# Masked queries and own-row scalings on ScalarE in 128x128 pieces instead of GpSimd, with new planner constants

## The chip, the cores and the metric

The kernel runs on all 8 cores of one Trainium2 chip, each core with its own program and no traffic between cores. The metric is the device time of the slowest core in microseconds. The median of three runs is 237.58 us (235.85 to 238.2).

## What is computed

Two transformer blocks in float32 on an input of 4 sequences, 1024 positions and 128 features. Every sub-block is followed by a residual sum and a normalisation over the features:

```
x = layernorm(x + attention0(x))   # 8 heads of 128, 2 key/value groups through a 32-wide latent, causal
x = layernorm(x + int8_ffn(x))     # rows and weights rounded to 127 steps, one 128x128 product
x = layernorm(x + attention1(x))   # 16 heads of 8, rotary positions, causal
x = layernorm(x + ternary_ffn(x))  # 128 -> 512 -> gelu -> 128 with weights rounded to -1, 0, 1
```

Layer 1's heads are only 8 features wide, so 4 heads (a unit, `HU = 4`) share one 32-row block of the keys, and the queries of one head are told apart by a mask: of the rotated queries, every row that does not belong to head j of its unit is multiplied by 0. Layer 0 and the int8 step are made for all 8 row tiles of a sequence on both cores that share it; of layer 1 each core makes only its own tile of each of the 4 pairs of tiles. The own tile is picked without a branch: x2 of the two tiles of a pair is multiplied by a flag (1 or 0 per core) each, and the two are added. These are the "own rows".

## The kernel before

Positions go in pairs of tiles (256 rows, `PAIRS = 4`); for layer 1 a pair is a slot s from 0 to 3. The attention is worked in 12 groups: 8 of layer 0 (pair by key/value group) and 4 of layer 1, one for each slot. Within a group three kinds of steps run:

- max steps: TensorE makes scores of queries by keys (L801) into a ring of three banks, VectorE takes the row maxima (L1258 with the causal mask, L1261 without). `split` turns the maxima of a batch into a high and a low part, TensorE transposes them (round `X`), ScalarE copies them out (L840), and SP copies them into rows of `queries` (L621).
- exp steps: TensorE makes the transposed scores with the maxima subtracted (L817) into a ring of two banks, ScalarE makes the exponential (L856); GpSimd zeroes the masked triangle (L970) where there is one.
- values steps: TensorE multiplies the exponentials by the values and sums them (L757, L764).

Between the groups lies a tail for each pair: `scale` and `Y` finish layer 0's attention, `norm1`, `QX`, `FF` and `norm2` the int8 step. Then layer 1 starts: `XT` transposes x2, `KS`, `QS` and `V1` project it, VectorE multiplies by the rotary tables, GpSimd adds (`rot`, L1016), ScalarE makes the high part (`hi`, L924), VectorE the low part (`lo`, L1219). GpSimd makes the masked queries of the high part and then of the low part (`heads_hi`, `heads`, L1026: one product of 128x512 each, the 128 query columns against the four head masks). SP waits for `heads_done` and issues 24 copies for the slot (L634, L635), after which max steps of that slot can run. `own` (L1007, L1009) makes the own rows on GpSimd, which are added much later, in `Z`. A finished slot goes through `A1`, `Z`, `norm3`, `XT3`, `H` (gelu), `O` and `norm4`.

Each engine has its instructions in one fixed order. A planner in the program (`engine_orders`) writes it before anything runs: it plays the steps through in time with a cost per engine (`COST`), puts the most urgent ready step next, and urgency is the longest chain of work that hangs on a step plus a bonus by name (`BONUS`, `EARLY`). `CHAIN` is what a step inherits from its successor of the same kind. The planned times play no part on the chip: there each engine takes its list in order and stands at every wait until it is met. `KEEP_WARM` puts matmuls without use (L781) ahead of named rounds. ScalarE's list holds exponentials, copies out of PSUM, `hi`, and the `take` of a finished group's sums (L863); SP's list holds the copies of maxima and the copies of queries and keys, one after the other.

## Time and profile before

| | |
|---|---|
| median of 3 runs | 237.58 us (235.85 to 238.2) |
| profiled execution | 234.29 us, span of its slowest core (3) 232.6 us; the other cores 230.5 to 232.3 |
| TensorE busy | 216.9 us (93%) |
| VectorE busy | 168.0 us (72%) |
| ScalarE busy | 127.9 us (55%) |
| GpSimd busy | 88.0 us (38%) |
| TensorE's granted clock, mean by core | 0.984 to 0.999 |

The span is from the first to the last instruction of the slowest core. A matmul counts as busy from its start to a modelled end, also while it stands in the pipeline. In the rows, PE is TensorE, DVE VectorE, ACT ScalarE, POOL GpSimd, SP SyncE (SPq its queue of issues); L1026 is line 1026 of the kernel; tensors are named output <- inputs, buffer numbers left out. In a timeline, neighbouring instructions of one kind are merged into one line with their count, and the bracket tells how long the engine was idle before and what ended it.

### The profile page before, as it was taken

The page shows a single profiled execution, that of the slowest core. Times are in us where ns is not written, and L with a number is a line of the kernel's source. Part 1 is how long each engine was busy: PE and PEld are TensorE (multiplying, and loading weights), DVE is VectorE, ACT ScalarE, POOL GpSimd, SP SyncE. Part 2 cuts the span into 40 slices and gives each one's busy share as a digit, 9 for nine tenths or more (in the row PEclk, how much of TensorE's full clock was granted, in tenths as well). Part 3 has the DMA queues.
Part 4 walks back from the last instruction along what each step waited for, and adds up shares of the span by engine and source line. Part 5 has one row for each costly group of instructions (what it writes and reads, how often), then busy time and mean ns, then how long its engine had stood idle before and what let it go on. Part 6 is the DMA issues. An engine that isn't in the chain of part 4 may idle for free.

```text
span 232.6 us, 5723 instructions; the slowest of 8 cores (230.5 to 232.6 us)
## 1 busy us (share of the span) xinstructions
PE 216.9 (93%) x1998; PEld 133.4 (57%) x1998; DVE 168.0 (72%) x555; ACT 127.9 (55%) x254; POOL 88.0 (38%) x146
## 2 busy tenths in 40 slices
PE   7987898899989999989999999999999999999882
PEld 4555465556547655665575456668556666555641
DVE  0399997678889999999889839998539986210531
ACT  2333547354654475445546545766476777788721
POOL 7200202977944753345245225426531111130331
PEclk9999999799999999999999999999999999999998
DMA  7940059220000003220232122100032100000000
GB/s 193 262 42 3 3 166 253 71 70 4 4 0 3 13 8 81 58 65 16 58 80 64 50 60 71 28 4 0 11 86 69 47 4 5 1 3 0 14 24 11
DMA packets 9932, 11.65 MB, mean 50 GB/s; under 512 B 2466, under 2 KB 7458, under 8 KB 9762
## 3 DMA queue, kind: packets, MB, share of 16 engines
q1 hardware_dynamic: 9808, 11.06, 18.4%
q0 software_dynamic: 96, 0.23, 0.7%
q8 instruction: 16, 0.26, 0.5%
q14 instruction: 12, 0.10, 0.1%
HBM read 4.59 MB, written 0.26 MB: 21 GB/s over the span
## 4 chain that ended last, share of the span: by engine, by line
PE 75%; DVE 8%; issue 6%; SPq 4%; ACT 3%; DMA 1%; POOL 0%; POOLq 0%; DVEq 0%; ACTq 0%
PE ps_s L801 16%; PE ps_st L817 16%; PE ps_acc L764 13%; PE ps_acc L757 9%; SPq L608 3%; PE ps_pt L781 3%; DVE scratch L1258 2%; PE ps_pt L714 2%; PE ps_pt L699 2%; PE ps_st L771 2%; PE ps_pt L718 1%; PE ps_pt L740 1%; PE ps_pt L745 1%; PE ps_pt L656 1%; ACT L844 1%
## 5 line engine op out<-in xcount | busy, mean ns | idle before, releaser
L856 ACT ACTIVATE probs<-ps_st 128x512 f32<-128x512 f32 x152 | 84.7, 595 | 49.9 <-PE ps_st L817 49.4
L1258 DVE CUSTOM_DVE_ANT_0 scratch<-ps_s,causal 128x256 bf16<-128x256 f32 (+3 forms) x128 | 63.6, 517 | 8.4 <-PE ps_s L801 7.1
L970 POOL TENSOR_SCALAR_AFFINE_SELECT probs<-probs 128x512 f32<-128x512 f32 (+1 forms) x40 | 22.1, 555 | 86.8 <-ACT probs L856 86.3
L1261 DVE TENSOR_REDUCE mx<-ps_s 128x1 f32<-128x512 f32 x64 | 43.9, 686 | 11.6 <-PE ps_s L801 11.1
L801 PE MATMUL ps_s<-KT,queries 96*128 96x512 f32 (+2 forms) x96 | 32.9, 416 | 3.3 <-DVE mx L1258 2.3
L817 PE MATMUL ps_st<-queries,KF 102*128 102x512 f32 x80 | 33.1, 447 | 1.4 <-ACT probs L856 1.3
L801 PE MATMUL ps_s<-KF,queries 100*128 100x512 f32 (+1 forms) x96 | 33.1, 397 | 0.1
L817 PE MATMUL ps_st<-queries,KT 98*128 98x512 f32 x72 | 26.5, 417 | 1.2 <-DMA queries<-mrow 1.2
L757 PE MATMUL ps_acc<-probs,V 128*9 128x128 f32 x640 | 24.6, 274 | 0.3 <-issue 0.3
L801 PEld LDWEIGHTS ps_s<-KT,queries 96*128 96x128 f32 x96 | 16.6, 194 | 13.5 <-issue 5.3
L764 PE MATMUL ps_acc<-probs,V 128*32 128x256 f32 (+1 forms) x320 | 22.4, 371 | 0.0
L764 PE MATMUL ps_acc<-probs,ones 128*32 128x256 f32 (+1 forms) x320 | 22.1, 368 | 0.0
L801 PEld LDWEIGHTS ps_s<-KF,queries 100*128 100x128 f32 x96 | 16.6, 189 | 9.6 <-DVE mx L1258 3.7
L817 PEld LDWEIGHTS ps_st<-queries,KF 102*128 102x128 f32 x80 | 14.5, 189 | 10.3 <-ACT probs L856 6.6
L757 PEld LDWEIGHTS ps_acc<-probs,V 128*9 128x9 f32 x640 | 13.7, 90 | 10.3 <-issue 7.5
L817 PEld LDWEIGHTS ps_st<-queries,KT 98*128 98x128 f32 x72 | 13.1, 193 | 5.7 <-ACT probs L856 2.5
L1001 POOL TENSOR_TENSOR OT<-OT,inverse 128x256 f32<-128x256 f32 x16 | 11.4, 733 | 12.8 <-ACT inverse L911 12.6
L994 POOL TENSOR_SCALAR var<-mv 128x2 f32<-128x2 f32 (+1 forms) x16 | 3.9, 241 | 27.6 <-DVE mv L1069 27.6
L764 PEld LDWEIGHTS ps_acc<-probs,ones 128*32 128x32 f32 x320 | 10.6, 113 | 5.7 <-issue 0.4
L863 ACT ACTIVATE OT<-ps_acc 128x512 f32<-128x512 f32 x12 | 7.2, 598 | 12.0 <-PE ps_acc L764 10.2
L781 PE MATMUL ps_pt<-causal,ident_b 128*128 128x512 bf16 x46 | 12.8, 382 | 0.6 <-DVE queries L1103 0.3
L764 PEld LDWEIGHTS ps_acc<-probs,V 128*32 128x32 f32 x320 | 7.3, 109 | 10.1 <-issue 7.7
(144 smaller groups left out, 290.5 us busy)
## 6 DMA issues: line engine op xcount, KB each, us to landing
queries<-QHLm SPq DMA_DIRECT2D x48, 64.0 KB, 2.0
queries<-QHL SPq DMA_DIRECT2D x24, 64.0 KB, 2.8
KF<-QHL SPq DMA_DIRECT2D x48, 32.0 KB, 1.9
rope<-rope_in SPq DMA_DIRECT2D x1, 1024.0 KB, 8.6
packB<-packB_in SPq DMA_DIRECT2D x1, 965.0 KB, 7.4
xT<-xT_in SPq DMA_DIRECT2D x2, 256.0 KB, 4.5
xr<-xr_in SPq DMA_DIRECT2D x1, 512.0 KB, 13.6
packB<-packB_in SPq DMA_DIRECT2D x1, 512.0 KB, 5.4
```

The source lines that it names most:

```text
L608: sp.dma_start(raw(dst), raw(src[rows, g, :].rearrange("p (c n) -> p c n", n=PAIR))).then_inc(qt_in[g][j], 16)
L757: last = pe.matmul(acc[BLOCK * j:BLOCK * j + HD1 + 1, P * u:P * u + P], V1[:, i, HU * u + j, :], pr[:, P * j:P * j + P], start=(u == 0 and ...
L764: last = pe.matmul(acc[BLOCK * j:BLOCK * j + LAT, at + n0:at + n0 + n], w, pr[:, n * k:n * k + n], start=(u is not None and i == 0 and at ...
L781: pe.matmul(bank(*a)[:, :], ident_b[:, :], causal0[:, 0:256].bitcast(BF16), start=True, stop=True)
L801: pe.matmul(ps_s[m % S_RING][:, 0:wide], q, k, start=True, stop=True).then_inc(s_full, 1)
L817: pe.matmul(out[:, :], k, q, start=True, stop=True).then_inc(st_full, 1)
L856: act.activation(probs[:, e % PROBS_RING, :], ps_st[e % ST_RING][:, :], ACT.Exp, scale=SCALE[GROUPS[E_STEPS[e][0]][0]]).then_inc(st_free, 1)
L863: act.activation(OT[:, G % 2, :], ps_acc[G % ACC_RING][:, :], ACT.Copy).then_inc(acc_free, 1)
L970: return pool.affine_select(out=view, in_=view, compare_op=ALU.is_ge, fill=0.0, base=0, pattern=[[0, heads], [1, P]], channel_multiplier=-1)
L1001: pool.tensor_tensor(half, half, inverse[:, G % 2, :], ALU.mult).then_inc(refined, 1)
L1258: dve.tensor_tensor_reduce(out=scratch[:, m % 2, 0:w], in0=src, in1=(causal0, causal1)[l][:, 512 - w:512], scale=1.0, scalar=LOWEST, op0=A ...
L1261: dve.reduce_max(dst, src, axis=AX.X).then_inc(s_free, 1)
```

## The change

The two masked products of each slot move from GpSimd to ScalarE, each as four copies of 128x128 with one scale per row (a column of the head mask); each piece counts on `heads_done`, so the waits on it count in eights. The two scalings of the own rows move to ScalarE in the same way, two pieces for each slot; GpSimd keeps the sum of the two and waits for `half_done`. As `halves` is one buffer, ScalarE waits before it for GpSimd's sum of the slot before. The planner's costs follow the move; some other costs, one `CHAIN` entry, one bonus and several `EARLY` entries change, and three warming matmuls are taken out and three put in elsewhere.

```diff
-CHAIN = {"exp": 600, "values": 400, "max": 700}
+CHAIN = {"exp": 600, "values": 200, "max": 700}
...
 KEEP_WARM = {
-    "F 11": 3, "Z 3": 1, "XT3 3": 10, "H (3, 0)": 1, "Y 0": 4, "H (3, 1)": 1, "XT3 1": 2, "X 4": 5, "FF 0": 1, "FF 2": 1, "O 0": 2, "A1 1": 6,
-    "F 9": 2, "X 0": 1, "QX 2": 2, "XT 1": 1, "QX 0": 3,
+    "F 11": 3, "Z 3": 1, "XT3 3": 10, "H (3, 0)": 1, "Y 0": 4, "H (3, 1)": 1, "XT3 1": 2, "X 4": 5, "O 0": 2, "A1 1": 6, "F 9": 2, "X 0": 1,
+    "QX 2": 2, "QX 0": 3, "X 3": 1, "F 10": 2,
 }
...
-    "scale": (('act', 800), ('pool', 1200), ('dve', 480)), "Y": (('pe', 870), ('dve', 1150), ('pool', 910)),
+    "scale": (('act', 800), ('pool', 1200), ('dve', 600)), "Y": (('pe', 870), ('dve', 1150), ('pool', 910)),
...
-    "A1": (('pe', 137), ('act', 160)), "Z": (('pe', 220), ('dve', 592), ('pool', 740)), "XT3": (('pe', 110), ('act', 160)),
-    "O": (('pe', 870), ('dve', 740), ('pool', 740)), "own": (('pool', 720),), "rot": (('pool', 855),), "hi": (('act', 462),),
-    "lo": (('dve', 645),), "heads": (('pool', 600),), "heads_hi": (('pool', 1250),), "gelu": (('act', 1350),), "exp_back": (('act', 2025),),
-    "split": (('dve', 480),), "norm1": (('dve', 2304),), "norm2": (('dve', 260),), "norm3": (('dve', 260), ('pool', 420)),
+    "A1": (('pe', 137), ('act', 160)), "Z": (('pe', 220), ('dve', 592), ('pool', 740)), "XT3": (('pe', 110), ('act', 96)),
+    "O": (('pe', 870), ('dve', 740), ('pool', 740)), "own": (('act', 500), ('pool', 460)), "rot": (('pool', 855),), "hi": (('act', 554),),
+    "lo": (('dve', 645),), "heads": (('act', 950),), "heads_hi": (('act', 950),), "gelu": (('act', 1350),), "exp_back": (('act', 2025),),
+    "split": (('dve', 480),), "norm1": (('dve', 2304),), "norm2": (('dve', 260),), "norm3": (('dve', 286), ('pool', 420)),
...
-        "own": lambda: [p("norm2", arg)], "rot": lambda: [r("KS", arg), r("QS", arg)] + ([p("lo", arg - 1)] if arg else []),
+        "own": lambda: [p("norm2", arg)] + ([p("own", arg - 1)] if arg else []), "rot": lambda: [r("KS", arg), r("QS", arg)] + ([p("lo", arg - 1)] if arg else []),
...
-    "SUM": -5000, "gelu": 10000, "QX": 60000, "A1": -23000, "XT3": 40000, "own": -10000, "rot": 60000, "take": 40000, "Q": 12000, "hi": 0,
+    "SUM": -5000, "gelu": 10000, "QX": 60000, "A1": -23000, "XT3": 40000, "own": -10000, "rot": 60000, "take": 40000, "Q": 12000, "hi": 5000,
...
-    "values 10": -1000, "max 9": 3000, "KS 1": -1000, "A1 2": 20000, "QS 3": 3000, "ternary (0, 0)": 3000, "exp 3": 1000, "norm2 0": 20000,
-    "rot 2": 8000, "XT 1": 3000, "Q (0, 0)": -300, "FF 3": 60000, "heads 1": -20000, "QS (2, 0)": -20000, "QS 0": 1000, "FF 0": 8000,
-    "XT 2": 300, "split 7": 3000, "KS 0": -8000, "norm4 2": -300,
+    "values 10": -1000, "max 9": 3000, "KS 1": -1000, "A1 2": 20000, "QS 3": 3000, "exp 3": 1000, "norm2 0": 20000, "rot 2": 8000,
+    "XT 1": 3000, "Q (0, 0)": -300, "FF 3": 60000, "heads 1": -20000, "QS (2, 0)": -20000, "QS 0": 1000, "FF 0": 8000, "XT 2": 300,
+    "split 7": 3000, "KS 0": -8000, "norm4 2": -300, "QD (0, 0, 0)": 8000, "rot 0": -60000, "lo 1": 300, "Q (1, 2)": 3000, "X 1": 1000,
+    "O 2": 3000,
...
                 elif name == "QS":
...
-                    sp.wait_ge(heads_done, s + 1)
+                    sp.wait_ge(heads_done, 2 * HU * (s + 1))
...
+                elif a[0] in ("heads_hi", "heads"):
+
+                    s = a[1]
+                    act.wait_ge(krot_lo, s + 1)
+                    if s:
+                        for u in range(UNITS1):
+                            act.wait_ge(qk_in[s - 1][u], 16 * 6)
+                    dst, src = (QHm, KH) if a[0] == "heads_hi" else (QLm, KL)
+                    for j in range(HU):
+                        act.activation(dst[:, j, :], raw(src[:, s % 2, PAIR:]), ACT.Copy, scale=parts["heads"][:, j:j + 1]).then_inc(heads_done, 1)
+                elif a[0] == "own":
+
+                    s = a[1]
+                    act.wait_ge(x2_done, s + 1)
+                    if s:
+                        act.wait_ge(xo_done, s)
+                    for t in range(2):
+                        act.activation(halves[:, t, :], x2[:, s % 2, t, :], ACT.Copy, scale=parts["flag"][:, t:t + 1]).then_inc(half_done, 1)
...
-                        act.wait_ge(heads_done, s - 1)
+                        act.wait_ge(heads_done, 2 * HU * (s - 1))
...
                 elif kind == "part" and a[0] == "own":
 
                     s = a[1]
-                    pool.wait_ge(x2_done, s + 1)
-                    for t in range(2):
-                        last = pool.tensor_scalar(halves[:, t, :], x2[:, s % 2, t, :], parts["flag"][:, t:t + 1], None, ALU.mult)
-                    then(last)
+                    pool.wait_ge(half_done, 2 * s + 2)
                     then(pool.tensor_tensor(xo[:, s, :], halves[:, 0, :], halves[:, 1, :], ALU.add))
...
-                elif kind == "part" and a[0] in ("heads_hi", "heads"):
-
-                    s = a[1]
-                    pool.wait_ge(krot_lo, s + 1)
-                    if s:
-                        for u in range(UNITS1):
-                            pool.wait_ge(qk_in[s - 1][u], 16 * 6)
-                    keep = parts["heads"].unsqueeze(2).to_broadcast([P, HU, P])
-                    dst, src = (QHm, KH) if a[0] == "heads_hi" else (QLm, KL)
-                    then(pool.tensor_tensor(dst[:, :, :], src[:, s % 2, PAIR:].unsqueeze(1).to_broadcast([P, HU, P]), keep, ALU.mult))
-                    if a[0] == "heads":
-                        pool.sem_inc(heads_done, 1)
```

## Rows read from the trace of the kernel before

**Rows 1.** Busy time by stretch: bounds in us, each engine's busy us, granted clock.

```profile
core 3: us, PE busy (x) PEld busy (x) DVE busy (x) ACT busy (x) POOL busy (x), PEclk, DMA share, GB/s
...
70.00:130.00 60.00, 58.83 (x536) 37.11 (x535) 56.24 (x186) 32.07 (x67) 28.30 (x43) 1.00 0.17 43
...
130.00:140.00 10.00, 9.93 (x113) 5.28 (x112) 5.34 (x20) 5.32 (x12) 1.79 (x4) 1.00 0.27 70
...
160.00:173.00 13.00, 12.59 (x153) 7.64 (x153) 5.97 (x21) 8.16 (x18) 6.81 (x11) 1.00 0.13 33
```

**Rows 2.** Waits: who for whom, total us, times, longest.

```profile
ACT probs L856 <- PE ps_st L817: 49.4, 65, 2.9
...
POOL QHLm L1026 <- DVE QHL L1219: 4.1, 2, 3.1
```

**Rows 3.** Timeline of VectorE, slot 3: start, length in us, idle before.

```profile
163.06 0.55 DVE L1219 TENSOR_TENSOR QHL<-krot,QHL 128x384 fp32r<-128x384 f32 x1
...
173.34 0.69 DVE L1261 TENSOR_REDUCE mx<-ps_s 128x1 f32<-128x512 f32 x1 [2.91 <-PE ps_s L801]
```

**Rows 4.** Timeline of GpSimd, the masked products.

```profile
83.63 2.16 POOL L1026 TENSOR_TENSOR QHLm<-QHL,packB 128x512 fp32r<-128x512 f32 x2 [3.08 <-DVE QHL L1219]
...
106.22 2.17 POOL L1026 TENSOR_TENSOR QHLm<-QHL,packB 128x512 fp32r<-128x512 f32 x2
...
126.88 2.24 POOL L1026 TENSOR_TENSOR QHLm<-QHL,packB 128x512 fp32r<-128x512 f32 x2
...
165.78 1.04 POOL L1026 TENSOR_TENSOR QHLm<-QHL,packB 128x512 fp32r<-128x512 f32 x1
```

**Rows 5.** Groups by line, GpSimd: count, busy us, mean ns, idle before.

```profile
L1026 POOL TENSOR_TENSOR QHLm<-QHL,packB 128x512 fp32r<-128x512 f32 x8 | 8.4, 1052 | 4.4 <-DVE QHL L1219 4.1
...
L1007 POOL TENSOR_SCALAR halves<-x,packB 128x128 f32<-128x128 f32 x8 | 4.8, 610 | 0.2 <-DVE x L1077 0.2
```

**Rows 6.** Timeline of VectorE, two operations alone and under GpSimd's.

```profile
42.43 0.42 DVE L1194 SCALAR_TENSOR_TENSOR aT<-OT 128x256 f32<-128x256 f32 x1
...
43.02 0.17 DVE L1186 TENSOR_TENSOR nms<-nm,nms 128x8 fp32r<-128x8 f32 x1
...
106.50 0.78 DVE L1186 TENSOR_TENSOR nms<-nm,nms 128x8 fp32r<-128x8 f32 x1
...
127.39 0.82 DVE L1194 SCALAR_TENSOR_TENSOR aT<-OT 128x256 f32<-128x256 f32 x1
```

**Rows 7.** Groups by line and shape, ScalarE: pieces of several widths.

```profile
L856 ACT ACTIVATE probs<-ps_st 128x512 f32<-128x512 f32 x152 | 84.7, 595 | 49.9 <-PE ps_st L817 49.4
...
L909 ACT ACTIVATE inverse<-OT 128x256 f32<-128x256 f32 x8 | 3.3, 412 | 0.1
...
L924 ACT ACTIVATE QHL<-krot 128x384 fp32r<-128x384 f32 x4 | 2.1, 527 | 2.4 <-POOL krot L1016 2.4
...
L840 ACT ACTIVATE xT<-ps_pt 128x128 f32<-128x128 f32 x8 | 2.2, 276 | 6.1 <-PE ps_pt L733 3.5 <-PE ps_pt L727 2.4
...
L903 ACT ACTIVATE QHL<-ps_pt,packB 128x128 f32<-128x128 f32 x4 | 1.5, 368 | 0.9 <-PE ps_pt L740 0.6
```

**Rows 8.** Timeline of ScalarE, single steps.

```profile
46.05 0.27 ACT L840 ACTIVATE mrow<-ps_pt 16x128 fp32r<-16x128 f32 x1
...
160.77 1.09 ACT L856 ACTIVATE probs<-ps_st 128x512 f32<-128x512 f32 x2 [1.41 <-PE ps_st L817]
...
163.69 0.27 ACT L840 ACTIVATE mrow<-ps_pt 32x128 fp32r<-32x128 f32 x1 [0.59 <-PE ps_pt L689]
...
164.50 0.60 ACT L863 ACTIVATE OT<-ps_acc 128x512 f32<-128x512 f32 x1 [0.54 <-PE ps_acc L757]
```

**Rows 9.** Chain that ended last: four warming matmuls.

```profile
52.76 0.88 PE ps_pt L781 x4
```

**Rows 10.** Timeline of VectorE, idle stretch between 133 and 137.

```profile
136.68 0.69 DVE L1261 TENSOR_REDUCE mx<-ps_s 128x1 f32<-128x512 f32 x1 [3.35 <-PE ps_s L801]
```

**Rows 11.** Timeline of SyncE's queue, the next copies of maxima.

```profile
49.34 10.99 SPq L621 DMA_DIRECT2D queries<-mrow  x4
```

More of the change, by code:

```diff
@@ L544, in two_blocks @@
         krot_hi, krot_lo = sem("krot_hi"), sem("krot_lo")
-        xo_done = sem("xo_done")
+        xo_done, half_done = sem("xo_done"), sem("half_done")
         stats_ready, rstd_ready = sem("stats_ready"), sem("rstd_ready")
```

## The prediction

> **What bounds the kernel now.** I read the busy time by stretch first [rows 1]. TensorE looks full everywhere (58.83 of 60 us from 70 to 130), but a matmul that stands waiting in the pipeline counts as busy, so that column decides little. The reader is to look at VectorE beside it: 56.24 of 60 us from 70 to 130. It makes the row maxima back to back there and is the bound. From 130 to 140 it works 5.34 us of 10, from 160 to 173 only 5.97 of 13: there something else ends last. ScalarE has 32.07 of 60 and GpSimd 28.30 of 60: neither is a bound, but ScalarE is the fuller one.
>
> Second, the waits [rows 2]. ScalarE's exponentials wait 49.4 us in all for TensorE's scores, so ScalarE has slack, in pieces of 0.8 us on average (65 waits). GpSimd's masked products waited 4.1 us, twice, for VectorE's low part of the rotated keys (3.1 us the longest): the step that moves has a wait ahead of it.
>
> Third, the timeline of slot 3, the last of layer 1. VectorE ends the low part at 163.06 + 0.55 = 163.61 us [rows 3]; GpSimd ends the second product at 165.78 + 1.04 = 166.82 [rows 4], 3.21 us later, with another small step between the two products. The transfers follow, and VectorE, after 2.91 us of idleness, gets the first score of slot 3 at 173.34 [rows 3]. This chain bounds 160 to 173, and all later maxima hang on it.
>
> **GpSimd's work leaves.** Eight masked products at 1052 ns are 8.4 us, eight scalings at 610 ns are 4.9 us [rows 5]: 13.3 us less on GpSimd. No wait of the trace has TensorE held by GpSimd's masks, so the emptier engine alone is worth nothing. What is worth something is its effect on VectorE. The 128x8 subtraction of the maxima takes 0.17 us at 43.02 but 0.78 at 106.50; the operation on OT takes 0.42 at 42.43 but 0.82 at 127.39 [rows 6]. Both long ones lie wholly under a GpSimd product: 106.22 to 108.39 and 126.88 to 129.12 [rows 4]. So 0.61 + 0.40 = 1.0 us of VectorE's time, in the stretch where VectorE is the bound, goes away with the products. Ends: -1.0 and 0 (another GpSimd step may fall on the same operations in the new order). I take -1.0, the value the rows show.
>
> **ScalarE's work comes.** No row shows a 128x128 piece from SBUF with a scale per row. From SBUF 256 columns take 412 ns and 384 take 527 [rows 7]: 115 per 128 columns, so 297 for 128. An operand per row: from PSUM 128x128 takes 276 without and 368 with one, 92 more [rows 7]. A piece alone is thus 389 ns. Neighbours overlap: two exponentials of 595 ns [rows 7] take 1.09 together [rows 8], 0.10 less. Four pieces: 0.39 + 3 x 0.29 = 1.26 us; the two of the own rows 0.68; a slot 2 x 1.26 + 0.68 = 3.2 us, four slots 12.8. The ends of a piece are 0.18 us (276 less the overlap) and 0.39 (no overlap); I take 0.29, since most pieces have a neighbour. The planner counts 0.95 for four and 0.50 for two, so it is short by 0.31 and 0.18 each time.
>
> The products of slots 0 to 2 start at 83.63, 106.22 and 126.88 [rows 4], so their blocks fall between 70 and 130: 9.6 us into ScalarE's 60 - 32.07 = 27.9 idle ones. An exponential behind a block starts up to 1.26 us later; VectorE has three score banks, 3 x 0.69 = 2.07 us of work [rows 3], to go on with. I cost this at 0. If that cover is gone, what the planner does not know of comes through: 6 x 0.31 + 3 x 0.18 = 2.4 us. Below 0 it cannot go, as no exponential starts earlier for work put before it.
>
> By the Trainium skill, page VectorE: DVE Perf Modes, section on the TRN2 errata, an operation of ScalarE that reads SBUF pays a fixed extra cost per instruction, so many small tiles pay it many times, and tiles of 512 columns or more are advised: a rule against this change. Its 224 + columns cycles at 1.2 GHz would make an estimated 293 ns of each piece, 2.35 us of eight, and the sum 236.1; for 256 columns it gives 400 ns where the trace has 412.
>
> **Slot 3.** Eight pieces are 2.5 us, and the copy of the maxima (0.27 at 163.69 [rows 8]) likely comes first: 2.8 us after the low part against 3.21. Ends: 2.5 us, a gain of 0.7; and with the take of the sums too (0.60 at 164.50 [rows 8]) 3.4 us, a loss of 0.2. I take -0.4. The 24 transfers behind it are the same, on the same queue behind the same wait, and the copies of the maxima behind them shift with them.
>
> **The added waits.** ScalarE now stands for VectorE's low part, for the previous slot's transfers and for the normalised rows, with exponentials queued behind, and TensorE's scores and VectorE behind those. The nearest price is GpSimd's 4.1 us [rows 2]; the other end is 0, since the planner places the step only where it holds it ready. I take 0 and make 4.1 a rival. GpSimd's sum of the own rows waits for ScalarE with masks and scalings behind it; GpSimd is idle half the stretch [rows 1], 0.
>
> **Constants.** Three warming matmuls go and three come; four took 0.88 us [rows 9], so 0.22 each: 0, ends -0.66 and +0.66. The costs and bonuses issue nothing. But value steps now inherit 200 instead of 400 from their successor, so TensorE's whole order shifts towards maxima and exponentials. Where order costs time now: VectorE idle for 3.35 us at 136.68 [rows 10] while TensorE runs value products; and a copy of maxima that ScalarE had made at 46.32 [rows 8] but SP issued only at 49.34 [rows 11], 3.0 us later. The trace cannot say whether a new order closes such a gap or opens another: 0, ends -3.35 and +3.35.
>
> **Sum.** -1.0 - 0.4 = -1.4 us. The profiled execution (234.29, span 232.6) would be 232.9; it lies 3.3 below the median of 237.58, which I carry over: 236.2. About 1% (2.4 us) is what a measurement of this kernel can tell from no change, so this is no change that can be told, on the fast side.
>
> **Rivals.** *The order closes an idle stretch* of VectorE: the 3.35 us at 136.68 go too. For it: values lose weight, and those idle microseconds stand behind value products. Against it: VectorE cannot use more than those gaps, and TensorE's values must be made some time. -1.4 - 3.35 gives 232.8; from -2.4 on it is told from no change, so one third of the gap is enough. Chance 0.38.
>
> *ScalarE waits in its own line*: the 4.1 us that GpSimd stood for VectorE now hold the exponentials, 3.08 of them ahead of 83.63 us [rows 4]. For it: the waits exist, and the planner is short on every block before them. Against it: GpSimd had nothing else to do there, and the planner can put exponentials first. -1.0 + 4.1 gives 240.7. It decides from 3.4 us of ScalarE's waiting on VectorE. Chance 0.13.
>
> *Small pieces fill ScalarE*: with 9.6 us more it is busy 41.7 of 60 us, and with slack in pieces of 0.8 us, half the addition finds no gap: 4.8 - 1.0 gives 241.4. Chance 0.05, since the score banks cover a block. The rule on small tiles named above points this way.
>
> *Collisions stay*: other GpSimd steps fall on the same operations of VectorE, and slot 3 gains nothing, so that the change does not do what it says: 237.6. Chance 0.05.
>
> **The numbers.** The forecast has 0.39; its own range goes from 235.2 (slot 3's gain in full, 0.3 more, and the warming's 0.66) to 239.2 (2.4 us of uncovered blocks, and slot 3 at its loss, 0.6). Faster by over 1%: 0.38. Within 1%: 0.39 + 0.05 = 0.44. Slower: 0.13 + 0.05 = 0.18. The range goes from 232.5, just past the first rival's price, to 239.8, and leaves out the two slow rivals. The time is that of the forecast, the likeliest case.
>
> **What would show it.** The collisions: no 128x8 subtraction above 0.2 us under a GpSimd step between 100 and 130. The pieces: near 0.3 to 0.4 us in the groups by line. Slot 3: the eighth piece within 2.8 us of the low part's end, and the first score for slot 3 near 172. The waits: none of ScalarE on VectorE's low part above 1 us. VectorE's idleness between 130 and 140: 4.7 us if the order did nothing, near 1 if the first rival is right. The forecast is wrong if ScalarE's waiting moves from scores to VectorE, or if the first score of slot 3 comes more than 2.4 us earlier or later.

## The result, and the profile after

The changed kernel takes 241.31 us (median of 4, 239.15 to 242.42) against 236.72 (235.57 to 238.2) for the kernel before, taken beside it: the ratio is 1.0227, interval 1.0177 to 1.0276. It is slower by 2.3%, where the prediction had 236.2 us and no telling difference. The profiled execution took 241.56 us, its span on core 7 is 239.8. Executions in a slower state are left out of all ratios; the profiled executions of two runs below (eight more warming matmuls; new, then old from slot 2 on) were in it, and are read here only on cores and in stretches at the full clock.

Lines have moved: the pieces are L922 (masked queries) and L930 (own rows), the exponential is L857, the take L864, the low part L1223, the maxima without mask L1265. First the parts of the change that the prediction priced. Groups by line and form: count, busy us, mean ns, idle before.

```profile
L922 ACT ACTIVATE QHLm<-QHL,packB 128x128 fp32r<-128x128 f32 x32 | 10.0, 390 | 1.4 <-DMA queries<-QHLm 1.4
...
L930 ACT ACTIVATE halves<-x,packB 128x128 f32<-128x128 f32 x8 | 2.7, 391 | 0.0
```

10.0 + 2.7 = 12.7 us of pieces; 12.8 were priced. VectorE's two long operations of [rows 6] are short in its timeline after, as priced:

```profile
106.18 0.17 DVE L1190 TENSOR_TENSOR nms<-nm,nms 128x8 fp32r<-128x8 f32 x1
...
126.85 0.42 DVE L1198 SCALAR_TENSOR_TENSOR aT<-OT 128x256 f32<-128x256 f32 x1
```

By the Trainium skill, page SBUF — State Buffer, section Who interferes with whom, a VectorE instruction with two inputs in SBUF contends with a GpSimd instruction that reads SBUF. The traces agree: 0.78 us beside GpSimd's product, 0.17 without it.

Then the slot at which the loss is seen. VectorE, and ScalarE with TensorE, at the start of slot 3 on core 7:

```profile
167.09 0.55 DVE L1223 TENSOR_TENSOR QHL<-krot,QHL 128x384 fp32r<-128x384 f32 x1
...
180.31 0.69 DVE L1265 TENSOR_REDUCE mx<-ps_s 128x1 f32<-128x512 f32 x1 [9.13 <-PE ps_s L802]
```

```profile
167.99 0.28 ACT L841 ACTIVATE xT<-ps_pt 128x128 f32<-128x128 f32 x1 [1.93 <-PE ps_pt L728]
168.17 2.44 ACT L922 ACTIVATE QHLm<-QHL,packB 128x128 fp32r<-128x128 f32 x8
170.51 1.05 ACT L857 ACTIVATE probs<-ps_st 128x512 f32<-128x512 f32 x2
...
171.14 0.49 PE L818 MATMUL ps_st<-queries,KF 102*128 102x512 f32 x1 [1.79 <-ACT probs L857]
```

The low part ends at 167.64 instead of 163.61, the first score comes at 180.31 instead of 173.34, after 9.13 us of idleness instead of 2.91 [rows 3]. (The rows of before are of core 3; up to the 21st exponential, at 62.87 and 63.08 us, the two cores are level to 0.2 us.) The pieces end at 170.61, 2.97 us after the low part; GpSimd took 3.21. So the block is no longer than it was, but it stands in ScalarE's line: two exponentials wait behind it, and TensorE stands 1.79 us for the bank that they free. In VectorE's waits, its wait for scores of the maxima without mask is the largest:

```profile
DVE mx L1265 <- PE ps_s L802: 19.4, 11, 9.1
```

Last, busy time by stretch on core 7 (columns as in [rows 1]), and the spans of two cores:

```profile
70.00:130.00 60.00, 57.56 (x531) 36.36 (x526) 54.73 (x184) 37.68 (x89) 18.14 (x31) 1.00 0.17 43
130.00:140.00 10.00, 9.61 (x112) 4.72 (x111) 4.45 (x15) 6.46 (x16) 2.08 (x4) 1.00 0.23 60
...
173.00:190.00 17.00, 17.00 (x151) 9.41 (x151) 8.49 (x23) 8.35 (x17) 1.90 (x3) 0.71 0.25 65
```

```profile
core 6: 233.7 us, clock 0.999
core 7: 239.8 us, clock 0.960
```

From 173 to 190 the granted clock of core 7 is 0.71 on average: part of it at the lower of the two levels (1.2 instead of 2.4 GHz). Cores 1, 3, 5 and 7 have such a stretch from about 172 on, the others none, and their spans are 237.5 to 239.8 against 233.7 to 236.0. Before, no core had it there.

### The profile page after: what moved, and what is told of

It is laid out like the page before. It is cut to its first block, busy times and chain, and to the rows that moved or that the text cites. A ratio compares the mean times of both kernels' runs of the same rounds, so it can differ in the third digit from the quotient of the medians.

```text
span 239.8 us, 5741 instructions; the slowest of 8 cores (233.7 to 239.8 us)
## 1 busy us (share of the span) xinstructions
PE 219.5 (92%) x1998; PEld 133.7 (56%) x1998; DVE 166.6 (69%) x555; ACT 139.2 (58%) x294; POOL 74.6 (31%) x130
## 4 chain that ended last, share of the span: by engine, by line
PE 66%; DVE 11%; issue 7%; SPq 6%; ACT 6%; DMA 2%; POOL 0%; POOLq 0%; DVEq 0%; ACTq 0%
PE ps_st L818 15%; PE ps_s L802 14%; PE ps_acc L765 11%; PE ps_acc L758 9%; SPq L635 3%; DVE scratch L1262 3%; SPq L636 3%; PE ps_pt L782 3%; ACT QHLm L922 2%; PE ps_pt L700 2%; PE ps_st L772 1%; PE ps_pt L741 1%; DMA queries<-mrow 1%; PE ps_pt L746 1%; DMA queries<-QHLm 1%
## 5 line engine op out<-in xcount | busy, mean ns | idle before, releaser
L857 ACT ACTIVATE probs<-ps_st 128x512 f32<-128x512 f32 x152 | 84.9, 594 | 50.0 <-PE ps_st L818 49.6
L1265 DVE TENSOR_REDUCE mx<-ps_s 128x1 f32<-128x512 f32 x64 | 43.9, 686 | 19.7 <-PE ps_s L802 19.4
L818 PE MATMUL ps_st<-queries,KF 102*128 102x512 f32 x80 | 35.1, 469 | 2.9 <-ACT probs L857 2.9
L802 PE MATMUL ps_s<-KT,queries 96*128 96x512 f32 (+2 forms) x96 | 33.4, 417 | 3.5 <-issue 2.2
L802 PE MATMUL ps_s<-KF,queries 100*128 100x512 f32 (+1 forms) x96 | 34.0, 405 | 0.8 <-DVE mx L1262 0.7
L818 PE MATMUL ps_st<-queries,KT 98*128 98x512 f32 x72 | 27.7, 424 | 2.8 <-DMA queries<-mrow 1.7
L758 PE MATMUL ps_acc<-probs,V 128*9 128x128 f32 x640 | 26.3, 287 | 0.0
L818 PEld LDWEIGHTS ps_st<-queries,KF 102*128 102x128 f32 x80 | 15.5, 203 | 11.5 <-ACT probs L857 7.4
L864 ACT ACTIVATE OT<-ps_acc 128x512 f32<-128x512 f32 x12 | 7.2, 598 | 11.3 <-PE ps_acc L765 8.8
L782 PE MATMUL ps_pt<-causal,ident_b 128*128 128x512 bf16 x46 | 12.7, 383 | 0.6 <-DVE queries L1107 0.3
```

What stands on the lines that cost most here:

```text
L758: last = pe.matmul(acc[BLOCK * j:BLOCK * j + HD1 + 1, P * u:P * u + P], V1[:, i, HU * u + j, :], pr[:, P * j:P * j + P], start=(u == 0 and ...
L782: pe.matmul(bank(*a)[:, :], ident_b[:, :], causal0[:, 0:256].bitcast(BF16), start=True, stop=True)
L802: pe.matmul(ps_s[m % S_RING][:, 0:wide], q, k, start=True, stop=True).then_inc(s_full, 1)
L818: pe.matmul(out[:, :], k, q, start=True, stop=True).then_inc(st_full, 1)
L857: act.activation(probs[:, e % PROBS_RING, :], ps_st[e % ST_RING][:, :], ACT.Exp, scale=SCALE[GROUPS[E_STEPS[e][0]][0]]).then_inc(st_free, 1)
L864: act.activation(OT[:, G % 2, :], ps_acc[G % ACC_RING][:, :], ACT.Copy).then_inc(acc_free, 1)
```

## The experiments

All ratios are to the kernel before, run beside.

| run | ratio | interval |
|---|---|---|
| move alone, constants of before | 1.0354 | 1.0316 to 1.0391 |
| new constants alone | 1.0010 | 0.9989 to 1.0032 |
| eight more warming matmuls | 1.0151 | 1.0103 to 1.0200 |
| old order, pieces put in | 1.0280 | 1.0223 to 1.0337 |
| old order, slot 3 behind the take | 1.0109 | 1.0030 to 1.0187 |
| old order, slots 0 to 2 alone | 1.0133 | 1.0083 to 1.0184 |
| old order, slot 3 alone | 1.0033 | 0.9996 to 1.0070 |
| old order, own rows alone | 1.0032 | 1.0008 to 1.0057 |
| old order, slots 0 to 2 in twos | 1.0315 | 1.0271 to 1.0359 |
| old order, slots 0 to 2, own place | 1.0133 | 1.0083 to 1.0182 |
| old order, slot 3 shared | 1.0071 | 1.0044 to 1.0098 |
| new order, own place | 1.0225 | 1.0160 to 1.0290 |
| new order, slot 3 given back | 1.0294 | 1.0238 to 1.0350 |
| new order, slots 0 to 2 given back | 1.0241 | 1.0202 to 1.0281 |
| new order, all given back | 1.0235 | 1.0182 to 1.0288 |
| new, then old from slot 2 on | 1.0234 | 1.0185 to 1.0282 |
| new, then old from group 9 on | 1.0120 | 1.0067 to 1.0172 |
| old, then new from slot 2, GpSimd | 1.0138 | 1.0078 to 1.0198 |

To place a loss, I took from the traces of all eight cores when a step starts after the 21st exponential of its core (before any step that moves), the median over cores, less the same of before. Positive is late, in us. This leaves out the head of the program, which differs from one profile to the next whatever the kernel: the 21st exponential starts at 60.8 to 63.5 us (medians over cores), in before at 61.7. "exp 41" is the 41st exponential. Two cautions for reading it: where the lists differ, a single step can come early or late by its new place alone (in the changed kernel the 41st exponential is 1.2 us late, the 42nd 0.5 us early), and behind slot 3's low part the medians also hold cores at the lower clock, in the runs that have such cores there.

| run | exp 41 | low part, slot 1 | take 6 | take 7 | low part, slot 3 | take 9 | first score, slot 3 | last exp |
|---|---|---|---|---|---|---|---|---|
| changed kernel | 1.2 | -0.8 | -0.4 | 2.2 | 4.5 | 0.1 | 5.6 | 4.7 |
| all given back | 1.9 | -0.8 | 0.0 | 1.7 | 3.9 | -0.4 | 4.9 | 4.0 |
| new, own place | 1.2 | -0.8 | -0.4 | 1.5 | 3.7 | -0.6 | 4.9 | 4.0 |
| eight more warming | 1.2 | -0.8 | -0.4 | 2.2 | 4.4 | 0.1 | 4.9 | 4.1 |
| old, pieces put in | 1.4 | 1.4 | 2.4 | 2.2 | 2.5 | 4.5 | 5.8 | 5.8 |
| old, behind the take | 1.4 | 1.4 | 2.4 | 2.2 | 2.4 | 2.5 | 2.5 | 2.5 |
| old, slots 0 to 2 | 1.4 | 1.4 | 2.4 | 2.2 | 2.2 | 2.2 | 2.2 | 2.2 |
| old, slots 0 to 2 in twos | 0.5 | 1.9 | 3.0 | 5.6 | 5.6 | 5.6 | 5.6 | 5.6 |
| old, slot 3 alone | 0.0 | 0.0 | 0.0 | 0.1 | 0.1 | 0.1 | 0.1 | 0.1 |
| old, own rows alone | 0.0 | 0.0 | 0.0 | 0.4 | 0.7 | 0.7 | 0.7 | 0.7 |
| new, then old from slot 2 (cores 1, 2) | 1.2 | -0.8 | -0.4 | 2.1 | 2.3 | 2.4 | 2.4 | 2.8 |
| new, then old from group 9 | 1.2 | -0.8 | -0.4 | 2.2 | 2.5 | 2.5 | 2.5 | 3.0 |
| old, then new, GpSimd | 0.0 | 0.0 | 0.0 | 1.0 | 3.2 | -1.1 | 2.9 | 1.6 |

**The two halves of the change.** The first theory was that the planner writes another order because of the move.

```diff
 move alone: constants of before, but
-"own": (('pool', 720),), "heads": (('pool', 600),), "heads_hi": (('pool', 1250),)
+"own": (('act', 500), ('pool', 460)), "heads": (('act', 950),), "heads_hi": (('act', 950),)
```

> The move to ScalarE with the chain weights, bonuses, warming list and other costs of before, planned anew. Theory order (the move itself changes the plan around slot 3, so that its chain of projection, rotation, masks and transfers comes later): the planner's own end for this kernel is 6 us later than before, so slower than before by 2 to 3%, at least as slow as the changed kernel. Rival constants (the new constants, not the move, put the chain late): within 0.5% of before.

Measured 1.035, above the 2 to 3% expected. Its trace is level up to the first score of slot 3 (0.2 us late) and 8.5 us late by the 105th exponential, with the lower clock from about 172 (168 on core 6) on all eight cores. So the planner writes a third order here, which loses at another place than the changed kernel: none of the transposed scores behind group 9's sums stands ahead of slot 3's first score in TensorE's list (ten do in the changed kernel, eight in before). Why it loses behind that score, no run shows. The converse has all new constants but the masked products, scalings and their costs on GpSimd:

> The masks and the own rows stay on GpSimd as before; chain weights, bonuses, warming list and the costs of unmoved steps are the new ones. Theory order: within 1% of before (0.99 to 1.01), rotation of slot 3 near 160 us, first score of slot 3 near 172. Rival constants: 1.015 to 1.03, rotation of slot 3 near 163 to 164 us.

Measured 1.001: the constants are harmless by themselves. The `CHAIN` entry, to which the prediction gave a new order, does nothing here: with 400 put back the planner writes the same lists.

**The old order with the pieces put in.** If the order is the loss, the order of before with the pieces should be free of it. Each block stands in ScalarE's list where GpSimd's product stood in time:

```diff
+PUT = [..., (('part', 'heads_hi', 1), ('exp', 48)), (('part', 'heads', 1), ('exp', 49)), ...,
+       (('part', 'heads_hi', 3), ('take', 9)), (('part', 'heads', 3), ('take', 9))]
+for step, at in PUT:
+    ORDER["act"].insert(next(n for n, x in enumerate(ORDER["act"]) if x == at), step)
```

> The move to ScalarE with the order of before kept on TensorE, VectorE and SyncE: the moved steps are put by hand into ScalarE's list, at the places where the plan of before had them on GpSimd, and taken out of GpSimd's list. Theory order: the move without a new plan costs little: 0.995 to 1.008, masks of slot 3 ready 2.5 to 3 us after the low part, no low clock near 172. Rival queue (pieces on ScalarE hold the exponentials and so TensorE in any order): 1.015 to 1.03, and exponentials of the slots 1 and 2 later by 1 us and more.

Measured 1.028: the theory fell, the rival held. ScalarE and TensorE on core 5 of this run:

```profile
164.29 2.44 ACT L926 ACTIVATE QHLm<-QHL,packB 128x128 fp32r<-128x128 f32 x8
166.76 0.60 ACT L868 ACTIVATE OT<-ps_acc 128x512 f32<-128x512 f32 x1
170.57 0.28 ACT L845 ACTIVATE xT<-ps_pt 128x128 f32<-128x128 f32 x1 [3.21 <-PE ps_pt L732]
...
167.41 0.66 PE L698 MATMUL ps_pt<-ident,OT 128*128 128x128 f32 x4 [2.19 <-ACT OT L868]
```

The take of group 9 stands 2.44 us behind the pieces, and TensorE stands 2.19 us for the take; afterwards the clock of six cores drops. Four runs divide this loss. First slot 3's pieces go behind the take:

```diff
-(('part', 'heads_hi', 3), ('take', 9)), (('part', 'heads', 3), ('take', 9))
+(('part', 'heads_hi', 3), ('round', 'A1', 1)), (('part', 'heads', 3), ('round', 'A1', 1))
```

> The kernel of the run with the order of before (1.028), but ScalarE makes slot 3's eight pieces behind the take of group 9's sums instead of ahead of it. Theory (ScalarE's line): there the take stood behind 2.44 us of pieces and TensorE, full of group 9's and 10's work, behind the take; so 2.5 to 3 us come back, ratio 1.012 to 1.020, and TensorE's granted clock stays above 0.9 between 165 and 185 us. Rival (the blocks of slots 0 to 2 have cost it all by then): 1.025 to 1.031, as that run.

Measured 1.011, a little under the range expected (1.012 to 1.020), with no lower clock there on any core. In the timeline of core 5 TensorE now waits 0.18 us for the take:

```profile
166.30 0.60 ACT L868 ACTIVATE OT<-ps_acc 128x512 f32<-128x512 f32 x1 [0.48 <-PE ps_acc L762]
166.79 2.44 ACT L926 ACTIVATE QHLm<-QHL,packB 128x128 fp32r<-128x128 f32 x8
...
166.95 0.66 PE L698 MATMUL ps_pt<-ident,OT 128*128 128x128 f32 x4 [0.18 <-ACT OT L868]
```

Then one part alone each, the rest on GpSimd (slot 3 behind the take; slots 0 to 2; own rows):

> Order and constants of before; only the masked queries of slot 3 are made by ScalarE, behind the take of group 9's sums; slots 0 to 2 and the own rows stay on GpSimd. Theory (what costs is what stands behind a block in ScalarE's line; here ScalarE idles in before): 0.997 to 1.005, eighth piece about 3 us after the low part, as GpSimd's product was. Rival (pieces from SBUF are bad in themselves, wherever they are): 1.005 to 1.012.

> Order and constants of before; the masked queries of slots 0 to 2 are made by ScalarE, those of slot 3 and the own rows by GpSimd. Theory (each block holds exponentials and takes that VectorE and TensorE soon need; in the run with the old order slot 3's chain was already some 3 us late when it began): 1.010 to 1.018. Rival (three score banks cover blocks of 1.26 us, and only slot 3 costs): 0.996 to 1.004.

> Order and constants of before; only the two scalings of the own rows of each slot are made by ScalarE, all masked queries by GpSimd. Theory: blocks of 0.68 us that nothing needs soon: 0.997 to 1.004. Rival (any piece on ScalarE ahead of its exponentials is passed on in full, 2.7 us in all): 1.006 to 1.012.

Measured 1.003, 1.013 and 1.003: the theory each time. By the table of lags slot 3 costs 0.1 us, the own rows 0.7, slots 0 to 2 2.2, all of it made at slots 0 and 1; 0.2 of their 2.4 comes back by the take of group 7. How it is made stands in the timelines of slots 0 to 2 alone, core 4, at slot 1 (ScalarE, then TensorE, then VectorE):

```profile
104.56 0.60 ACT L861 ACTIVATE probs<-ps_st 128x512 f32<-128x512 f32 x1 [0.69 <-PE ps_st L822]
105.06 1.27 ACT L926 ACTIVATE QHLm<-QHL,packB 128x128 fp32r<-128x128 f32 x4
106.23 0.58 ACT L861 ACTIVATE probs<-ps_st 128x512 f32<-128x512 f32 x1
106.70 1.27 ACT L926 ACTIVATE QHLm<-QHL,packB 128x128 fp32r<-128x128 f32 x4
107.88 0.58 ACT L861 ACTIVATE probs<-ps_st 128x512 f32<-128x512 f32 x1
108.48 0.27 ACT L845 ACTIVATE mrow<-ps_pt 16x128 fp32r<-16x128 f32 x1
...
106.86 0.50 PE L822 MATMUL ps_st<-queries,KT 98*128 98x512 f32 x1 [0.37 <-ACT probs L861]
...
109.42 0.50 PE L822 MATMUL ps_st<-queries,KT 98*128 98x512 f32 x1 [0.28 <-ACT probs L861]
...
111.79 0.42 DVE L1283 CUSTOM_DVE_ANT_0 scratch<-ps_s,causal 128x256 bf16<-128x256 f32 x1 [1.25 <-PE ps_s L806]
```

Before, on the same core, the two exponentials ran as a pair at 104.36 and the copy of the maxima at 106.88; VectorE had no idle time there. Now each exponential is held by a block, TensorE stands for its bank (two banks for transposed scores), its list moves on late, and VectorE runs out of scores for 1.25 us. The three banks of scores do not help, since the engine that fills them is the one that stands.

Is it the length of a block? The same eight pieces in twos ahead of four exponentials:

```diff
-heads_hi (4 pieces), exp, heads (4 pieces), exp
+two (2 pieces), exp, two, exp, two, exp, two, exp
```

> The run with slots 0 to 2 alone on ScalarE in the order of before (1.0133), but each slot's eight pieces stand as four twos ahead of four exponentials one after the other, not as two fours; slot 2's wait stays. Theory (what costs is how long one exponential is held, since TensorE's line stands at the transposed scores whose bank that exponential frees): 1.004 to 1.010. Rival (the added work costs, however it is cut): 1.012 to 1.016.

Measured 1.032, worse than both expected. Right behind slot 0 the loss is smaller, as the theory has it (0.5 us by the 41st exponential, not 1.4), but the masks are ready later, their transfers too, and slot 2's first pieces on core 2 stand 3.34 us for slot 1's transfers, with the exponentials behind them:

```profile
132.65 0.69 ACT L930 ACTIVATE QHLm<-QHL,packB 128x128 fp32r<-128x128 f32 x2 [3.34 <-DMA queries<-QHLm]
```

The run does not separate length from lateness; it shows that what shorter blocks save, later masks can cost. Is that wait for transfers the loss of the changed kernel (1.35 us on core 7, 1.92 on core 6)? Slot 1's masks got a place of their own, so that slot 2 need not wait, in the new order and in the old:

```diff
-x4 = sb("x4", [P, PAIRS, D])
+x4, masks = views("x4", (0, (PAIRS, D), F32), (0, (2 * HU, P), F32R))
...
-    act.wait_ge(qk_in[s - 1][u], 16 * 6)
+    act.wait_ge(qk_in[0 if s == 2 else 2][u], 16 * 6)
```

> The changed kernel, but slot 1's masked queries have a place of their own in memory (that of x4, not yet in use), so that slot 2's pieces no longer wait for slot 1's transfers, 1.9 us in the changed kernel. Order the same. Theory (that wait holds two exponentials, then the take of group 7, then slot 3's chain): slot 3's rotated keys come 1.5 to 2 us earlier, ratio 1.006 to 1.016. Rival (the blocks' own length and the lower clock are all of it): 1.019 to 1.026.

> The run with slots 0 to 2 alone on ScalarE in the order of before (1.0133, of which slot 2 added some 1.0 us and slot 1 some 1.4), with that same place of its own for slot 1's masks. Theory: slot 2's step falls to 0.3 or less, slot 1's stays: 1.008 to 1.011. Rival (the wait is covered): 1.012 to 1.015.

Measured 1.0225 and 1.0133, both as without it: the rivals held. By the lags the wait is worth 0.7 us in the new order by the take of group 7. In the old one it is nothing on six cores, where the wait is 0.4 us at most; but on cores 3 and 5 it is 2.2 and 2.5 us, and they are 3.4 and 3.7 us late by that take, where with the own place all eight are 2.2 us late. The ratios are too coarse to show it.

**Can slot 3's chain be made shorter?** GpSimd makes one mask and ScalarE the other, side by side, in the order of before:

> Order and constants of before; of all steps only slot 3's masked low parts are made by ScalarE, behind the take of group 9's sums, while GpSimd makes slot 3's masked high parts: the two run side by side. Theory (slot 3's chain from the low part to the transfers sets the first score, VectorE idles 2.91 us there): masks ready some 1.3 us earlier, 0.992 to 0.997. Rival (transfers or TensorE's line set the first score): 0.998 to 1.004.

Measured 1.007, the rival and a little more. On core 6 SP issues the slot's first copy 2.67 us after the low part's end (163.76, 166.43), before 3.29 (163.42, 166.71), and yet VectorE gets the first score after the same idleness, 2.92 us (before 2.91). TensorE has no wait ahead of those scores: its list of group 10's products sets them, not the masks. SP's queue, TensorE and VectorE on core 6:

```profile
166.43 0.53 SPq L639 DMA_DIRECT2D KF<-QHL  x1
...
172.34 0.62 PE L762 MATMUL ps_acc<-probs,V 128*9 128x128 f32 x16
172.89 0.97 PE L806 MATMUL ps_s<-KF,queries 100*128 100x512 f32 x3
...
173.51 0.69 DVE L1286 TENSOR_REDUCE mx<-ps_s 128x1 f32<-128x512 f32 x1 [2.92 <-PE ps_s L806]
```

By the last exponential the lag is 0.1 us (median; 0.8 and 1.0 on cores 4 and 6, already there at the take of group 7). Behind it every core of this execution takes 15.9 to 16.3 us to its end, where before took 15.4 to 15.5; why is open. No version tried beats the kernel before.

**The lower clock.** Eight warming matmuls at the place where TensorE stands:

```diff
-"X 3": 1, "F 10": 2,
+"X 3": 1, "F 10": 2, "Z 1": 8,
```

> The changed kernel with eight more warming matmuls ahead of round Z of slot 1, in the hole that TensorE has while ScalarE makes the masks of slot 3. Theory clock (half of the loss is TensorE at its lower clock from 172 us on, in four of eight cores): no core falls to the lower clock near 172, the slowest core falls to 235 to 237 us of span, ratio to before 1.005 to 1.015. Rival order alone (the clock follows, but costs little): 1.018 to 1.028, as the changed kernel.

Measured 1.015: no core is at the lower clock from 165 to 185 (core 7 is at 1.00 from 170 to 180, where the changed kernel has 0.64). The slowest span, 241.1 us on core 6, missed the 235 to 237 expected; that core is late in the head, with its 21st exponential at 66.93 us. The other two thirds of the loss stay. Against 1.0227 the clock is worth some 0.8%, or 1.8 us of the slowest core; as the two intervals overlap (1.0103 to 1.0200, 1.0177 to 1.0276), this is a rough figure.

**The new order with the work given back.** By now the pieces cost 2.5 us in the old order; does the same work make the 4.7 us of the changed kernel? In its own order slot 3, slots 0 to 2, or everything goes back to GpSimd:

```diff
+BACK = [(('part', 'heads_hi', 3), ('round', 'Z', 1)), (('part', 'heads', 3), ('round', 'Z', 1))]
+for step, at in BACK:
+    ORDER["act"].remove(step)
+    ORDER["pool"].insert(next(n for n, x in enumerate(ORDER["pool"]) if x == at), step)
```

> The changed kernel in its own order, but slot 3's masked queries are made by GpSimd again (at the same place of the plan); slots 0 to 2 and the own rows stay on ScalarE. Theory (slot 3's eight pieces hold the exponentials for which TensorE stands 1.78 us, and the lower clock comes from that): 1.008 to 1.015, the granted clock between 165 and 185 us above 0.95 on all cores. Rival (the loss is made before, slots 0 to 2 and the order): 1.018 to 1.025.

> The changed kernel in its own order, but the masked queries of slots 0 to 2 are made by GpSimd again; slot 3's and the own rows stay on ScalarE. Theory (this order was planned around the blocks of slots 0 and 1, and only slot 2's block of eight, some 1.5 us by the take of group 7, is seen): 1.014 to 1.020. Rival (the three slots cost here what they cost in the order of before, 2.2 us and more): 1.008 to 1.013.

> The order and constants of the changed kernel on all engines, but every masked query and every scaling of the own rows is made by GpSimd again. Theory (what costs is the work in ScalarE's line, not where TensorE's and VectorE's steps stand): 1.001 to 1.007. Rival (the new order itself is the loss): 1.014 to 1.024.

Measured 1.029, 1.024 and 1.024, the first two above both ranges, the third with the rival. This was the surprise of the study: with nothing left on ScalarE the new order is as slow as the changed kernel. My theory of a loss in ScalarE's line fell for this order. VectorE on core 6, first with all given back, then in the changed kernel (neither has the lower clock there):

```profile
168.48 0.55 DVE L1246 TENSOR_TENSOR QHL<-krot,QHL 128x384 fp32r<-128x384 f32 x1
...
178.78 0.69 DVE L1288 TENSOR_REDUCE mx<-ps_s 128x1 f32<-128x512 f32 x1 [5.69 <-PE ps_s L808]
```

```profile
164.87 0.55 DVE L1223 TENSOR_TENSOR QHL<-krot,QHL 128x384 fp32r<-128x384 f32 x1
...
175.28 0.69 DVE L1265 TENSOR_REDUCE mx<-ps_s 128x1 f32<-128x512 f32 x1 [6.32 <-PE ps_s L802]
```

Counted from the core's 21st exponential (at 63.44 and 60.05 us), the low part comes at 105.04 and 104.82 us: the same step at the same time, block or no block. In before it is 100.07 on this core. Not every core is like it. Of the cores that keep their clock behind the head, the last exponential is 3.6 to 4.2 us late in the changed kernel (cores 0, 2, 4 and 6); with all given back it is 4.1 on core 6, but 2.5 to 2.6 on cores 1, 3 and 5. So the order makes 2.5 to 4.1 us of lateness by itself. What the pieces add to it is nothing on core 6; on the odd-numbered cores, which are 3.4 us late at the low part with all given back and 4.1 to 4.5 with the pieces, it is some 1 us.

What differs from before is the lists. Slot 3's transposition `XT 3` stands behind the transposed scores of 95 exponentials in TensorE's list, before behind those of 92. VectorE's low part stands behind `F 9`, for whose product VectorE waits 1.35 us; before it stood ahead. And from the transposition of group 9's sums on, TensorE makes ten transposed-score products before slot 3's first score, where it made eight. With all given back cores 0, 2 and 4 still have the lower clock from about 174 and core 7 from 169, with slot 3 given back cores 3 and 7: ScalarE's block is not needed for that either.

**Which part of the order?** Three lists spliced from both, each engine's list cut at one planned time:

> All steps moved to ScalarE as in the changed kernel. The order is that of the changed kernel up to the take of group 6's sums and that of before from there on, with slot 2's two fours each between exponentials and slot 3's eight pieces behind the take of group 9. Theory (the changed kernel's loss is made by its order after slot 2: slot 3's chain begins behind all of group 9's exponentials): the first part has lost nothing by then (-0.4 us), slot 2 and 3 add 0.1, so 0.996 to 1.004. Rival (the moved work costs some 2 us in any order): 1.008 to 1.014.

> As the run above, but the order of the changed kernel holds longer, up to the 86th exponential, and that of before begins ahead of the transposition of slot 3's normalised rows (XT 3). Theory (by then the take of group 7 is late by some 2 us with its chain, and the rest, 2.3 us by the low part of slot 3, comes behind): 1.004 to 1.011. Rival (all is lost behind it, or all ahead of it): under 1.002, or 1.018 and more.

> The converse, with nothing moved: GpSimd makes all masked queries and scalings. Order of before up to the take of group 6's sums, then that of the changed kernel. Theory (the new order after slot 2 is the loss by itself): 1.015 to 1.025, the first score of slot 3 late by 4 us and more. Rival (the loss needs the first part of the new order too): 0.998 to 1.006.

Measured 1.023, 1.012 and 1.014. The third leaves the theory narrowly (1.015 was its lower end) and its first score is 2.9 us late where 4 were expected, but the rival's 1.006 lies outside its interval: the new order after slot 2 loses by itself, without the move. By the last exponential 1.6 us of it are left, so it is a part of the loss and not the whole. The second splits the loss at `XT 3`: 2.2 us by the take of group 7 ahead of it, and the old order behind it adds 0.8 where the new one added 2.5 (1.9 in the run with eight more warming matmuls, where no core has the lower clock there). The first missed: ScalarE's pieces of slot 2 come ahead of the next exponentials there and stand 2.92 us for slot 1's transfers, here on core 1:

```profile
127.11 1.28 ACT L922 ACTIVATE QHLm<-QHL,packB 128x128 fp32r<-128x128 f32 x4 [2.92 <-DMA queries<-QHLm]
```

Cores 1 and 2, which keep their clock, go from 0.4 us early to 2.1 late there; the six others are at the lower clock from about 131 and lose more. So a wait for the same transfers, which costs nothing where it is 0.3 us, goes here with a loss of 2.5 us; that the wait makes all of it is read from the timeline, no run took it away. Which single step of the new order loses how much is open: no run moved one alone.

## Why the prediction was wrong

**Collisions**: right. Both operations are back at 0.17 and 0.42 us, and VectorE's busy time fell from 168.0 to 166.6. (One other 128x8 subtraction, at 90.65, now takes 0.34 us instead of 0.17, beside GpSimd's zeroing of a triangle.) The gain doesn't reach the end.

**Price and number of the pieces**: right. 390 ns alone, eight in 2.44 us, where 0.39 and 2.5 were worked out. By the Trainium skill, page ScalarE: Activation LUTs, section What ACT_TABLE_LOAD costs, an activation takes 186 ns + 0.833 ns per column, each operand per row 93 more, and neighbours overlap by 93: an estimated 386 ns for one and 2.44 us for eight, and the trace agrees. The 293 ns that the prediction worked out from the Trainium skill are without the operand per row. The rule on small tiles that it cites from the Trainium skill points to the right side, but the same pieces in the old order lost 2.5 us with slot 3's behind the take and 5.8 with them ahead of it, so the fixed cost of a piece is not what decided.

**An exponential behind a block, costed at 0**: this step failed. The cover named was three score banks of VectorE. TensorE fills them in one fixed list in which the transposed scores of the held exponential stand first; it stood 0.37 and 0.28 us at one slot and VectorE then 1.25. Slots 0 to 2 cost 2.2 us in the old order. That this is close to the prediction's 2.4 for a cover that is gone is luck: its 2.4 were what the planner counts too little on all blocks of three slots, the own rows too, and the 2.2 are made at slots 0 and 1 by masks that were put in by hand.

**Slot 3, costed at -0.4**: the size of the block was nearly right (2.97 us after the low part, against 2.8 worked out and 3.21 before), but the step was placed on the path wrongly. The prediction let the masks and transfers bound 160 to 173; in the old order TensorE's list sets the first score, as the shared masks showed, where a first copy 0.62 us sooner behind the low part brought nothing. And the low part itself came 4 us later on core 7, which no term held.

**Added waits, costed at 0**: some 0.7 us in this order, and nothing of it for the low part. The rival with ScalarE in its own line had the side right and the wait wrong: ScalarE stood for the previous slot's transfers, not for VectorE, and it was the smaller part.

**Constants and order, costed at 0, ends -3.35 and +3.35**: the largest miss, and the step on which the forecast fell. The prediction saw that the order would change but laid it to one constant, which changes nothing here, and gave it no sign. The new constants alone were 1.001; the order that the planner writes around ScalarE's added work measures 1.0235 with nothing moved. By the last exponential it loses 4.0 us (median), 2.5 to 4.1 on cores that keep their clock, so the term belonged near its upper end, and the lower clock comes on top. The planner bought level ground up to the take of group 6 (-0.4 us, where the old order had lost 2.4) and paid after it. Of the changed kernel's 4.7 us the order is the larger part and the pieces the smaller (0.7 between the medians, nothing to some 1 us by core). The prediction's own sign of failure was met: the first score of slot 3 came more than 2.4 us later.

**The lower clock** had no term; it is some 1.8 us of the slowest core by the run with more warming matmuls. In the profiled execution core 7's last exponential is 7.3 us late, where the cores at full clock are 3.6 to 4.2 late.

**The other rivals**: the idle stretch of VectorE did not close, the likeliest of the rivals fell (4.45 us of work from 130 to 140, before 5.34). *Small pieces fill ScalarE* was priced at 241.4, on the measured 241.3 by luck: with every piece taken off ScalarE the new order is as slow, and ScalarE is busy 37.68 us from 70 to 130, not 41.7.

## What to carry to other kernels

When work moves to an engine that serves a nearly full one, ask at each block who stands for the instruction behind it; banks downstream cover only if the engine that fills them doesn't stand too. Where a planner writes the lists, test the order without the move and the move without the order: here each loses alone (1.024 and 1.011 to 1.028), and the two losses hardly add (1.023). A late step costs most where the next work is already listed behind other work, so follow the list of the fullest engine up to the step that comes late.

## What the runs showed of the hardware

The same wait of TensorE was followed by the lower clock on one core and not on another: 1.79 us on core 7 (granted clock 0.64 from 170 to 180) and 1.78 us on core 6 (1.00) of one execution, at the same place of the list. All eight cores stand 1.78 to 1.82 us there; 1, 3, 5 and 7 fall, 0, 2, 4 and 6 don't. The spans of cores 7 and 6 are 6.1 us apart: 2.8 of it lie ahead of the 21st exponential (at 62.87 and 60.05 us), 3.3 between that and the last one, where core 7 has its stretch at the lower clock. So the slowest core, which is the metric, pays a stretch that four of the eight don't have.
